# Dense expert weights loaded behind the slot weights, and values, residual and second norm of second halves moved to later blocks

**Trace summary.** How to read it: one execution, slowest core, us unless ns; L and a number is a source line. 1 busy time by engine, 2 the same in 40 slices (tenths; PEclk the granted TensorE clock), 3 DMA queues, 4 the chain that set the end, 5 groups by cost and what they waited for, 6 DMA issues and landing times.

```text
span 177.7 us, 4785 instructions
## 1 busy us (share of the span) xinstructions
PE 157.0 (88%) x1755; PEld 130.7 (74%) x1755; DVE 118.0 (66%) x392; ACT 98.0 (55%) x266; POOL 66.8 (38%) x68
## 2 busy tenths in 40 slices
PE   6779789998979998979935997988899999999993
PEld 3457568777767787867735876657799989889992
DVE  2598964766975786975781689884569635736632
ACT  2556685974288974288951255558253545334440
POOL 8159599420460000486026007777401005740000
PEclk9999999999999999999995699999999999999999
DMA  5989999996951199997117998984121221111110
GB/s 129 266 213 227 219 197 213 223 227 157 347 123 15 11 210 261 249 212 138 26 13 165 244 231 246 282 280 137 44 64 30 59 71 34 46 44 33 31 30 30
DMA packets 37671, 25.67 MB, mean 144 GB/s; under 512 B 16528, under 2 KB 33824, under 8 KB 37520
## 3 DMA queue, kind: packets, MB, share of 16 engines
q1 hardware_dynamic: 36064, 22.59, 54.6%
q0 software_dynamic: 992, 2.03, 4.4%
q10 hardware_dynamic: 592, 0.74, 1.4%
HBM read 11.59 MB, written 4.13 MB: 88 GB/s over the span
## 4 chain that ended last, share of the span: by engine, by line
PE 61%; DVE 22%; issue 7%; ACT 5%; DMA 2%; POOL 1%; SPq 0%; DVEq 0%; POOLq 0%
PE sc L843 11%; PE pt L873 8%; PE sc L1028 8%; PE sc L1013 8%; PE tile_ps L893 6%; DVE probsT L1330 5%; PE sc L959 4%; PE pt L973 4%; ACT probs L1154 3%; PE prep_ps L806 3%; DMA wqkv<-in_wqkv 2%; DVE neg_max L1312 2%; DVE q_sb L1282 1%; PE tile_ps L905 1%; POOL q_expand L673 1%
## 5 line engine op out<-in xcount | busy, mean ns | idle before, releaser
L1154 ACT ACTIVATE probs<-sc,neg_max 128x32 f32<-128x32 f32 (+7 forms) x128 | 39.5, 375 | 33.9 <-DVE neg_max L1316 20.9
L843 PE MATMUL sc<-windows,q_mix 128*64 128x128 f32 (+7 forms) x512 | 42.0, 304 | 6.3 <-issue 5.7
L843 PEld LDWEIGHTS sc<-windows,q_mix 128*64 128x64 f32 x512 | 27.4, 142 | 14.6 <-issue 9.9
L1330 DVE COPY probsT<-pt 128x512 f32<-128x512 f32 (+3 forms) x48 | 24.3, 507 | 11.9 <-PE pt L873 10.6
L873 PE MATMUL pt<-wide,probs 128*128 128x128 f32 (+3 forms) x172 | 26.6, 289 | 2.9 <-ACT probs L1154 2.9
L673 POOL TENSOR_TENSOR q_expand<-q_sb,wide 128x512 f32<-128x512 f32 x14 | 15.4, 1124 | 36.4 <-DVE v_one L1275 31.4
L873 PEld LDWEIGHTS pt<-wide,probs 128*128 128x128 f32 (+3 forms) x172 | 18.6, 135 | 8.5 <-ACT probs L1154 4.5
L1191 ACT ACTIVATE hT<-sc,packed 128x256 f32<-128x256 f32 x32 | 13.4, 471 | 16.8 <-PE sc L1013 16.8
L1316 DVE TENSOR_REDUCE neg_max<-sc 128x4 f32<-128x128 f32 (+7 forms) x32 | 16.0, 501 | 5.3 <-PE sc L852 4.6
L1529 DVE SCALAR_TENSOR_TENSOR x<-sc,gates,x 128x128 f32<-128x128 f32 x32 | 9.7, 346 | 14.1 <-PE sc L1028 14.1
L1028 PEld LDWEIGHTS sc<-packed,hT 128*128 128x128 f32 x128 | 16.7, 191 | 1.0 <-ACT hT L1191 0.2
(11 more groups left out here) (186 smaller groups left out, 248.7 us busy)
## 6 DMA issues: line engine op xcount, KB each, us to landing
packed<-in_packed SPq DMA_DIRECT2D x4, 514.0 KB, 7.8
windows<-kT SPq DMA_DIRECT2D x8, 256.0 KB
slot_in<-zeros SPq DMA_DIRECT2D x1, 2048.0 KB, 8.0
q_mix<-in_packed SPq DMA_DIRECT2D x7, 257.0 KB, 3.1
windows<-kT SPq DMA_DIRECT2D x8, 224.0 KB, 6.8
windows<-kT SPq DMA_DIRECT2D x8, 192.0 KB, 5.7
windows<-in_er SPq DMA_DIRECT2D x2, 672.0 KB, 9.5
windows<-in_packed SPq DMA_DIRECT2D x5, 257.0 KB, 3.3
```

The source lines that it names most:

```text
L843: pe.matmul(sc[n % 2][HP * half:HP * (half + 1), g, 0:keys], q_mix[:, b % 2, half, s, group, :, :].rearrange("p h r -> p (h r)"), windows[ ...
L1154: last = act.activation(probs[:, n % 3, g * pitch(n):g * pitch(n) + keys], sc[n % 2][:, g, 0:keys], ACT.Exp, bias=neg_max[:, n % 4, g:g + 1])
L1330: last = dve.tensor_copy(out, src)
```

**Timings so far.**

| | before |
|---|---|
| three timed executions | 178.34, 177.77, 180.9 us (median 178.34) |
| profiled execution, its own time | 179.91 us |
| its span in the trace | 177.7 us |
| mean granted TensorE clock | 0.981 |
| busy: PE, DVE, ACT, POOL | 157.0, 118.0, 98.0, 66.8 us |
| chain that ended last | PE 61%, DVE 22%, issue 7%, ACT 5%, DMA 2% |

**Task.**

```python
B, S, D, H, DH, E, HID = 4, 256, 128, 16, 8, 8, 256
xn = layernorm(x)
q, k, v = xn @ Wq.T + bq, ctx @ Wk.T + bk, ctx @ Wv.T + bv      # split into 16 heads of 8
a = softmax(causal((q @ k.T + skew(q @ Er.T)) / sqrt(8)))
x = x + (a @ v)                                                 # heads joined
xn2 = layernorm(x)
g = softmax(xn2 @ gate); top 2 of 8 kept, rescaled to sum 1
x = x + sum over e of g[e] * (relu(xn2 @ W1[e] + b1[e]) @ W2[e] + b2[e])
```

**Modification.** The four transfers of `packed` leave the loop over the blocks and are issued behind the 15 slot weights. For the second tile of each batch, `values` moves one block later; its turning and residual move two blocks later, from the third to the fifth block of the next batch. `norm2` moves one block later, into the block of the turning that reads it and ahead of that turning's copy; in the last batch of attention (block 24 on) the same shifts hold for the tiles of batch 2. On GpSimd `power` follows both `expand` steps of a batch where it stood between them.

```diff
-PACKED_FROM, PACKED_PARTS = 10, 4
+PACKED_PARTS = 4
...
-VALUES_AT = {LAST_BLOCK[_u] + 1 + LAG: _u for _u in range(TILES - 1)}
+VALUES_AT = {LAST_BLOCK[_u] + 1 + LAG + _u % 2: _u for _u in range(TILES - 1)}
...
-    for _i, _job_step in ((0, (_j, VALUES_T, 2 * _j + 1)), (3, (_j, LN2_T, None)), (4, (_j, GATE, None)),
+    for _i, _job_step in ((2, (_j, VALUES_T, 2 * _j + 1)), (3, (_j, LN2_T, None)), (4, (_j, GATE, None)),
...
-NORM_AT = {n - 1: j for n in range(BLOCKS) for j, step, u in TILE_AT[n] if step == LN2_T}
+NORM_AT = {n: j for n in range(BLOCKS) for j, step, u in TILE_AT[n] if step == LN2_T}
...
-                if PACKED_FROM <= n < PACKED_FROM + PACKED_PARTS:
-                    e0 = (n - PACKED_FROM) * E // PACKED_PARTS
-                    e1 = e0 + E // PACKED_PARTS
-                    sp.dma_start(packed[:, e0:e1, :], t["packed"][e0:e1].rearrange("e p f -> p e f")
-                                 ).then_inc(packed_loaded, 16)
...
                 sp.dma_start(weights(i), t["packed"][bass.ds(lane, 1), :, :].rearrange("e p f -> (e p) f")
                              ).then_inc(weights_loaded[i // 2], 16)
+            for e0 in range(0, E, E // PACKED_PARTS):
+                e1 = e0 + E // PACKED_PARTS
+                sp.dma_start(packed[:, e0:e1, :], t["packed"][e0:e1].rearrange("e p f -> p e f")
+                             ).then_inc(packed_loaded, 16)
...
                 expand(2 * b)
                 if b == 1:
                     heads(1, 0)
-                else:
-                    power(b - 2)
                 expand(2 * b + 1)
                 if b == 1:
                     heads(1, 1)
                     first_power(2, 4, TILES)
+                else:
+                    power(b - 2)
...
+                if n in NORM_AT:
+                    norm2(NORM_AT[n])
                 for j, step, u in TILE_AT[n]:
                     tile_out(j, step, u)
-                if n in NORM_AT:
-                    norm2(NORM_AT[n])
```

**Estimate beforehand.** The prediction took TensorE to bound the kernel, with one large hole at the start of batch 3. Its terms, -4.7 - 2.5 - 1.5 + 1.6 + 0.8 = -6.3 us, gave 172.0 us, range 169.5 to 175.5.

**Effect.** Faster: a run takes 3.2% less time than it did.

| | before | after |
|---|---|---|
| median | 179.35 us (177.77 to 180.9) | 173.08 us (172.5 to 173.49) |
| span of the profiled execution | 177.7 us | 171.0 us |
| mean granted TensorE clock | 0.981 | 0.998 |

The kernel is faster: the ratio is 0.968, with a 95% interval of 0.958 to 0.977. The forecast was 172.0 us, with 169.5 to 175.5. Every ratio here is of the undisturbed runs of both kernels, so it can differ a little from the quotient of the medians.

What follows compares the result with a forecast made beforehand.

Steps and rivals of the forecast that it cites:

- The main cause: Ahead of block 24, at the start of batch 3: with packed moved, TensorE's whole wait of 4.7 us for the diagonal goes.
- The two ways in which packed held up the queue: SyncE's queue ahead of batch 3's diagonal: four issues vanish (2.4 us), and ten transfers of windows take 4 us less.
- The clock term: Blocks 24 and 25, behind the hole: TensorE's granted clock is about half; the 2.5 us this costs go too.
- Moving values off the residual: At three batch starts: saves a wait of about 0.68 us, perhaps 1.5 us in all.
- The second norm in the same block as the turning that reads it: TensorE waits for VectorE, about 0.3 us twice and 1.0 us in block 29; 1.6 us lost in the sum.
- The later gathers of the slots: In the slots: the last power comes about 5.3 us later relative to the blocks, against 4.5 us of slack; 0.8 us lost.
- its net for the later values, residual and norm: At batch starts and in block 29: 1.5 us gained by values off the residual, against 1.6 us lost through norm2.

**Why the prediction was right, and which of its terms were off.**

The time came out near the forecast, 173.08 us against 172.0, and its main part by the mechanism that was forecast. Two terms were wrong by more than a microsecond, in opposite directions; that they nearly cancelled is luck.

**The main cause: the diagonal of batch 3 no longer waits behind packed.** TensorE stood idle for 4.74 us ahead of block 24, until the diagonal of `q_mix` had come in; with the gap filled by idle products, the trace names that transfer as what ended the wait. The forecast was that moving the 2 MB of dense weights off SyncE's queue takes all of it away. It did: the diagonal, forecast to start at about 75 us and to be in by 89, was issued from 73.85 to 86.34 us, and block 24 began at 88.44 us without a hole. The kernel with these four transfers moved and nothing else is 5.84 us shorter in its trace from block 8 on, of 6.93 us for the whole change; its runs take 174.2 to 174.6 us, 1.3 us more than the whole change. Moving values, residual, norm and power alone makes the kernel no faster than before (ratio 1.010, 1.003 to 1.016).

**The two ways in which packed held up the queue.** The forecast: 2.4 us for its own four issues and 4 us for slower issues of the ten transfers behind them. With all four at the old place but only 16 bytes a row, the issues alone made the diagonal's last issue 3.1 us later, the full bytes issued by ScalarE made it 3.4 us later; before the change it was 7.1 us later. The kernels without packed in that part of the queue differ by up to 1.3 us in the same stretch, so the issues cost 1.8 to 3.1 us, as forecast, and the bytes 2.1 to 3.4 us, if anything less than forecast. The Trainium skill's page "DMA: Bandwidth & Descriptors", section "Issuing engines are not separate DMA queues", says that transfers begun by several engines run on the same 16 DMA engines, and that beginning them elsewhere saves only the issuing time, usually small beside the transfer. The traces agree with both: the bytes from ScalarE still cost SyncE's queue 3.4 us, and before the change an issue of `packed` took 0.48 to 0.66 us, where its data took 5.1 to 11.5 us to land. It counts all the same, with nearly half of the delay, because what ran short was SyncE's time for issuing.

**The clock term was too large as a net gain: 2.5 us forecast, about 1.0 measured.** This is the step that failed most. With the hole kept and the clock kept up by 18 idle products, block 24 to block 30 took 2.06 us less in the trace, so the half clock (granted 0.57 from 95 to 102 us) was priced nearly right for that execution. The timed runs of that kernel were no faster than before (ratio 1.000, 0.995 to 1.005), and the runs of before did not all lose the clock: by their mean clocks, 0.981 to 0.999, the loss differs from run to run. But the forecast let these microseconds go in full. While TensorE stood idle, VectorE worked off the tables of the slots, and then waited itself for 3.45 us. With packed moved alone and the hole closed, VectorE was at these tables until 95.93 us, when the scores of block 24 had been done since 94.1 us: the same stretch took 17.23 us at full clock, not 16.17, with waits of TensorE for ScalarE and VectorE of 0.5 to 0.7 us. So 1.06 us of the 2.06 come back. The Trainium skill's page "TensorE: Matmul & The Clock Gate", section "Loop structure matters more than you think", shows a long wait for a DMA between matmuls as the loop in which TensorE's clock drops. The traces agree, and for a single wait: behind 4.74 us of idle time the granted clock was 0.57, and behind 2.64 us it was 0.59.

**Moving values off the residual was forecast at 1.5 us, and brought more.** With packed behind the slot weights in both, the later places shorten the stretch from block 8 to 24 by 1.98 us (53.15 to 51.17) and that from 24 to 27 by 0.92. The forecast counted the waits of `values` for the residual, of which two stood before (0.62 and 0.68 us; at the third batch start one of 0.65 us shows only once packed is moved). It missed two waits for ScalarE in each of two batches, 0.42 us for probabilities and 0.56 us for the rows of q ahead of the preparation's turnings, which also went. Against that stands a new wait of 0.69 us for the diagonal of batch 2. The rest of the gain is spread over short gaps that no one wait names. These gains count only because the queue was freed; with packed at its old place they turned into a longer hole (5.40 us).

**The second norm in the same block as the turning that reads it** was to cost 1.6 us in all: the waits are 0.51, 0.51 and 0.95 us, 2.0 in all. **The later gathers of the slots** were to cost 0.8 us, since they start later than their slack allows. They start 4.0 us later against block 30, not 5.3, and slots to dense takes 0.62 us more. With the second tile of batch 2 put back to its old places both losses were gone (8.51 us from block 27 to 30, 22.61 us from the slots to dense). But the late start alone does not make the loss: with the places moved and packed left where it was, the gathers start as late, all land within 3.7 us, and the slots take 22.61 us. It took gathers that landed late as well, up to 6.9 us after the change.

The sum in measured terms, in the traces from block 8 on: -4.85 us to block 24 by packed alone (the hole), -1.00 for the clock net of exposed work, -2.90 for the later places up to block 27, +1.19 from 27 to 30, +0.63 in the slots; together -6.93 us. The forecast had -4.7, -2.5, -1.5 and +2.4. Its clock term was 1.5 us too large and its net for the later values, residual and norm 2.0 us too unfavourable, so that the total missed by only 0.6 us in the traces. In the timed runs the gain is 6.3 us between the medians.

**What to carry to other kernels.**

When one engine issues nearly all transfers in program order, a large load that nobody needs yet delays each one behind it, by its issue and by its bytes; look for the hole far behind it, where the last of many small transfers is waited for, and compare the issue times ahead of it with those of a quiet stretch. An improvement of the schedule ahead of such a hole was worth nothing here until the hole was closed. And count a regained clock or a closed hole only net of what the other engines did in the meantime.

**What the runs showed of the hardware that was not expected.**

- Four transfers of 4 KB each (256 rows of 16 bytes) held up SyncE's queue nearly as long (3.1 us) as 2 MB issued by another engine (3.4 us). Both are single executions in a stretch that differs by up to 1.3 us between kernels of the same queue.
- Some gathers of the slots land later with packed's bytes behind the slot weights. The slowest of 15 took 6.5 to 6.9 us in the four kernels with these bytes there (median 3.7 to 4.4 us), and 3.7 to 5.1 us in the four without (median 3.2 to 3.7 us). Where the gathers started 5 us ahead of block 30 no product waited for them, whatever the bytes.
- Waits of 2.64 us and of 4.74 us were both followed by turnings at half clock (1.97 us for eight). A wait of 1.89 us ahead of block 16, in the kernel with packed on ScalarE's queue, was followed by a granted clock of 0.62 (64.5 to 69 us) and by turnings of 1.83 us, while behind the wait of 0.95 us after the change they stayed at 1.09 us.
